# Channel attention in a four-layer network: the softmax denominators are inverted with Ln, Exp and a Newton step

## The chip, the cores and the metric

The kernel runs on one core of a Trainium2 chip. Each engine of the core has its own instruction stream: TensorE (PE) multiplies matrices into PSUM, VectorE (DVE) and ScalarE (ACT) work on SBUF and PSUM, GpSimd (POOL) on SBUF, and SyncE (SP) issues transfers. Streams meet only at semaphores. The metric is the device time of one execution in microseconds, the median of several runs.

## The reference

The network has four layers, each `x + attention(norm(x)) + ffn(norm(x))` on 8 x 512 tokens of width 128. The change touches the attention of layer 2, in which a token's 16 heads attend over their own 64 channels, so every token has 16 score matrices of 64 x 64:

```
Q = (x @ Wq + bq).reshape(b, s, 16, 64) / 8
K = (x @ Wk + bk).reshape(b, s, 16, 64)
V = (x @ Wv + bv).reshape(b, s, 16, 64)
scores = einsum('bshq,bshk->bshqk', Q, K)     # masked where k > q
w = softmax(scores, axis=-1)
out = einsum('bshqk,bshk->bshq', w, V).reshape(b, s, 1024) @ Wo + bo
```

## The kernel before

`l2_attention` goes over 64 halves: 32 tiles of 128 tokens, and in each the first and then the second 8 heads. Tokens lie on partitions; a row of 512 elements holds 64 channels of 8 heads. Two sets of buffers (`slots`) alternate between halves, each with four PSUM banks: Q, V, the numerators (NUM, where K is also projected first) and the denominators (DEN).

A half is cut into 12 units of keys: eight of 4 keys, then four of 8 keys. A unit has fewer query columns the later its keys are, because of the mask, and its sizes are 2048, 1920, 1792, 1664, 1536, 1408, 1280, 1152, and then 2048, 1536, 1024, 512 elements. A unit u passes through six stages:

- `difference` (L1657, GpSimd): key minus a bound per query, into E. Five E buffers.
- `scores` (L1681, VectorE): E times Q, which lies in PSUM.
- `exp` (L1641, ScalarE): one activation for each key of the unit.
- `dens` (L1580, TensorE): E added into DEN by transposing matmuls.
- `times_v` (L1690, VectorE): EV = E times V, which lies in PSUM. Three EV buffers.
- `nums` (L1580, TensorE): EV added into NUM.

The order of all engines is one list, written out by step (L1534 to L1544). In step j of a half, each engine does `scores` and `exp` of the unit before the current one, `dens` and `times_v` of the one before that, and so on; each engine takes from the list only what is its own, in that order. Into this list the epilogue of the half before and the prologue of the next half are put:

- epilogue: in step 2 `inverse` (L1695, VectorE: the reciprocal of DEN into `inv`), in step 4 `quotient` (L1703, VectorE: NUM times `inv` into `out`), in step 5 `out` (TensorE, the product with Wo, into DEN's bank), in step 6 `add` (L1709, VectorE).
- prologue: in step 5 the projections (`k_mm`, `q_mm`, `v_mm`, TensorE), in step 6 `copies` (ScalarE: keys, K and R, L1628 to L1631) and `least` (L1669, a scan on VectorE), in step 7 `most` (the other scan) and `spread` (L1635, ScalarE), in step 8 `bound` (L1676, a predicated copy on VectorE).

`least` waits for R of `copies`. The first `difference` of a half waits for its `bound`; a `difference` also waits for `dens` and `times_v` of the unit five before it (its buffer). `out` waits for `quotient`, and so does the K projection two halves on. ScalarE gets a table load in front of an activation whose function the loaded table lacks; in this function all of ScalarE's work is Exp, Copy and Relu.

Of the kernel before, what the change touches and what calls it, by code (L numbers as in the profile page):

```python
# [10 lines left out]
ACT = mybir.ActivationFunctionType  # L11
ALU = mybir.AluOpType
# [892 lines left out]
def window_mask(c, ctx, name):  # L905
# [19 lines left out]
    out=(("PE", 1.88),), x_add=(("DVE", 0.28),), f_mm=(("PE", 0.57),), f_ev=(("ACT", 1.3),), f_turn=(("PE", 0.57),), f_norm=(("DVE", 4.8),),  # L925
# [539 lines left out]
def l2_attention(c, ins, x, xnT, wo):  # L1465
    H, C = 16, 64
    HH, HALVES = H // 2, 2 * TILES
# [7 lines left out]
    with ExitStack() as ctx:  # L1475
        sb = lambda name, shape, dt=F32: c.sb(ctx, name, shape, dt)
        w = lambda n: ins["L2_attn_" + n]
        own, pown = c.dve_own, c.pool_own
# [54 lines left out]

        stages = (("difference", 0), ("scores", 1), ("exp", 1), ("dens", 2), ("times_v", 2), ("nums", 3))  # L1534
        prologue = lambda g: [[("k_mm", g), ("q_mm", g), ("v_mm", g)], [("copies", g), ("least", g)], [("most", g), ("spread", g)], [("bound", g)]]
        epilogue = lambda g: {2: ("inverse", g), 4: ("quotient", g), 5: ("out", g), 6: ("add", g)}
        order, total = [s for step in prologue(0) for s in step], HALVES * U
        for step in range(total + U):
            g, j = divmod(step, U)
            order += [(name, step - lag) for name, lag in stages if 0 <= step - lag < total]  # L1540
            if g and j in epilogue(g - 1):
                order.append(epilogue(g - 1)[j])
            if 5 <= j < 9 and g + 1 < HALVES:
                order += prologue(g + 1)[j - 5]  # L1544
        nth = ordinals(order)
        (k_mm, q_mm, v_mm, copied, least, laid, bounds, differences, scaled, exped, den_mm, ev, num_mm, quotients, out_mm, added) = (
            c.sem("l2a_" + n) for n in ("k_mm", "q_mm", "v_mm", "copied", "least", "laid", "bounds", "differences", "scaled", "exped", "den_mm", "ev",
                                       "num_mm", "quotients", "out_mm", "added"))
        last = lambda g: g * U + U - 1
        Q_BANK, V_BANK, NUM, DEN = range(4)  # L1550

# [67 lines left out]
        def act(e):  # L1619
            for name, it in order:  # L1620
# [15 lines left out]
                elif name == "exp":  # L1636
# [4 lines left out]
                        i = e.activation(E[:, k, 0:seen(k0 + k)], E[:, k, 0:seen(k0 + k)], ACT.Exp)  # L1641
                    i.then_inc(exped)

        def pool(e):
            for name, it in order:
                if name == "difference":
                    sl, k0, nk, n = unit(it)
                    shape = [P, nk, n // HH, HH]
                    E = by_query(Es[it % EB], nk, n)
                    if it >= EB:  # L1650
                        e.wait_ge(den_mm, nth["dens", it - EB])
                        e.wait_ge(ev, nth["times_v", it - EB])
                    if it % U == 0:
                        e.wait_ge(bounds, nth["bound", it // U])
                    keys = sl["K"][:, k0 * HH:(k0 + nk) * HH].rearrange("p (k h) -> p k h", h=HH)
                    bound = sl["X"][:, 0:n].rearrange("p (q h) -> p q h", h=HH)
                    e.tensor_tensor(E, keys.unsqueeze(2).to_broadcast(shape), bound.unsqueeze(1).to_broadcast(shape), ALU.subtract).then_inc(differences)  # L1657

        def dve(e):
            for name, it in order:  # L1660
# [21 lines left out]
                elif name == "times_v":  # L1682
                    sl, k0, nk, n = unit(it)
                    e.wait_ge(exped, nth["exp", it])
                    if it % U == 0:
                        e.wait_ge(v_mm, nth["v_mm", it // U])
                    if it >= VB:
                        e.wait_ge(num_mm, nth["nums", it - VB])
                    values = c.ps[:, sl["bank"] + V_BANK, k0 * HH:(k0 + nk) * HH].rearrange("p (k h) -> p k h", h=HH)
                    e.tensor_tensor(by_query(Vs[it % VB], nk, n), by_query(Es[it % EB], nk, n),  # L1690
                                    values.unsqueeze(2).to_broadcast([P, nk, n // HH, HH]), ALU.mult).then_inc(ev)
                elif name == "inverse":
                    sl = slots[it % 2]
                    e.wait_ge(den_mm, nth["dens", last(it)])
                    e.reciprocal(sl["inv"][:, :], c.ps[:, sl["bank"] + DEN, :]).then_inc(own.up())  # L1695
                    inverted = own.n
                elif name == "quotient":
                    sl = slots[it % 2]
                    e.wait_ge(own.sem, inverted)
                    e.wait_ge(num_mm, nth["nums", last(it)])  # L1700
                    if it >= 2:
                        e.wait_ge(out_mm, nth["out", it - 2])
                    e.tensor_tensor(sl["out"][:, :], c.ps[:, sl["bank"] + NUM, :], sl["inv"][:, :], ALU.mult).then_inc(quotients)  # L1703
                elif name == "add":
                    i, s = divmod(it, 2)
                    e.wait_ge(out_mm, nth["out", it])
                    if it:
                        e.wait_ge(added, nth["add", it - 1])
                    e.tensor_tensor(x[:, i, :], x[:, i, :], c.ps[:, 4 * s + DEN, 0:P], ALU.add).then_inc(added)  # L1709
# [720 lines left out]
```

## Time and profile before

| | |
|---|---|
| median of 3 runs | 10652.31 us (10651.83 to 10658.29) |
| profiled execution | 10642.5 us, its span 10641.3 us |
| PE busy | 9061.7 us, 85% of the span |
| DVE busy | 8466.9 us, 80% |
| ACT busy | 4765.9 us, 45% |
| POOL busy | 3871.1 us, 36% |
| mean granted TensorE clock | 0.916 |
| layer 2's channel attention | about 6030 to 9267 us of the span |

The profile is of one execution. Shares of the whole span mix four layers with different limits, so what the change is worth has to be read in the stretch of the channel attention, 64 nearly equal halves. A row's duration is an instruction's own; instructions on one engine that don't depend on each other overlap a little, so that the next start is some 0.09 us ahead of the end. A wait inside an instruction (for a memory port, say) is in its duration and not among the waits.

### The profile page before, as it was taken

The numbers are of one execution on the slowest core, as the hardware profiler recorded it, in microseconds if no ns is written. First come the engines' busy times: TensorE is split into PE (matmuls) and PEld (weight loads), VectorE is DVE, ScalarE is ACT, GpSimd is POOL, SyncE is SP. The second block draws the span as 40 slices with busy tenths as digits, with TensorE's granted clock in tenths as the row PEclk, the third lists the DMA queues.
The fourth block names the chain that finished last, engine by engine and source line by source line (L and its number), as shares of the span: only waits on it lengthen the run. The fifth ranks groups of instructions, "written<-read, shape, count | busy, mean of one in ns | idle before, by whom it ended". The sixth has DMA issues, their size and how long they took to land. (4 is left out here: it accounts for less than half of the span.)

```text
span 10641.3 us, 230549 instructions
## 1 busy us (share of the span) xinstructions
PE 9061.7 (85%) x100183; PEld 6522.0 (61%) x100183; DVE 8466.9 (80%) x11259; ACT 4765.9 (45%) x9155; POOL 3871.1 (36%) x1555
## 2 busy tenths in 40 slices
PE   7975788799999999999999488888888888779977
PEld 5642222466666666666666377777777777746525
DVE  6677787788887877887888599999999999877532
ACT  5631332355555555555555244444444444312232
POOL 0000000222222322222223288888888888600000
PEclk9975787899999999999999699999999999889978
DMA  0000000111111111111111000000000000144300
GB/s 10 1 3 4 0 0 0 41 26 25 40 26 38 29 36 27 26 38 28 26 26 29 10 1 1 1 1 1 1 1 1 1 1 1 25 85 95 80 4 10
DMA packets 160386, 213.17 MB, mean 20 GB/s; under 512 B 52283, under 2 KB 76745, under 8 KB 158540
## 3 DMA queue, kind: packets, MB, share of 16 engines
q1 hardware_dynamic: 159372, 198.42, 8.1%
q8 instruction: 787, 12.89, 0.5%
q14 instruction: 227, 1.86, 0.1%
HBM read 100.77 MB, written 3.15 MB: 10 GB/s over the span
## 5 line engine op out<-in xcount | busy, mean ns | idle before, releaser
L1657 POOL TENSOR_TENSOR E<-K,X 128x2048 f32<-128x2048 f32 (+9 forms) x768 | 2722.9, 3577 | 671.0 <-DVE EV L1690 345.9
L1346 POOL TENSOR_TENSOR B<-raw,rot 128x512 f32<-128x512 f32 x768 | 1144.0, 1512 | 2788.8 <-DVE raw L1384 2788.8
L1641 ACT ACTIVATE E<-E 128x512 f32<-128x512 f32 (+63 forms) x4096 | 1355.0, 407 | 1683.9 <-DVE E L1681 1683.9
L1580 PE MATMUL ps<-ident,E 128*128 128x128 f32 (+15 forms) x10240 | 1377.5, 290 | 448.8 <-ACT E L1641 447.4
L1580 PEld LDWEIGHTS ps<-ident,E 128*128 128x128 f32 (+15 forms) x10240 | 1183.3, 138 | 551.1 <-ACT E L1641 508.7
L1681 DVE TENSOR_TENSOR E<-E,ps 128x2048 f32<-128x2048 f32 (+9 forms) x768 | 1317.5, 1715 | 6.5 <-POOL E L1657 6.5
L1690 DVE TENSOR_TENSOR EV<-E,ps 128x2048 f32<-128x2048 f32 (+9 forms) x768 | 1307.8, 1703 | 0.1
L1580 PE MATMUL ps<-ident,EV 128*128 128x128 f32 (+15 forms) x10240 | 1295.3, 280 | 0.0
L1580 PEld LDWEIGHTS ps<-ident,EV 128*128 128x128 f32 (+15 forms) x10240 | 1151.4, 134 | 31.9
L108 PE MATMUL ps<-qkv,xsT 128*128 128x512 f32 (+1 forms) x3072 | 1109.8, 604 | 57.4 <-ACT kT L1310 42.0
L1184 PE MATMUL ps<-ident,A 128*128 128x128 f32 x3072 | 712.7, 278 | 19.6 <-issue 9.8
L1184 PE MATMUL ps<-ident,B 128*128 128x128 f32 x3072 | 707.4, 276 | 2.8 <-issue 2.8
L113 PE MATMUL ps<-ident,E 128*128 128x128 f32 x4352 | 592.6, 281 | 48.8 <-ACT E L1292 31.8
L108 PEld LDWEIGHTS ps<-qkv,xsT 128*128 128x128 f32 (+1 forms) x3072 | 360.2, 164 | 405.7 <-issue 325.6
L113 PEld LDWEIGHTS ps<-ident,E 128*128 128x128 f32 x4352 | 494.0, 144 | 161.2 <-issue 89.1
L1390 DVE TENSOR_TENSOR A<-raw,rot 128x1024 f32<-128x1024 f32 x384 | 576.9, 1502 | 1.0
L1384 DVE TENSOR_TENSOR raw<-raw,inv 128x1024 f32<-128x1024 f32 x384 | 557.9, 1453 | 17.8 <-DVE inv L901 0.4
L1299 ACT ACTIVATE B<-ps 128x1024 f32<-128x1024 f32 x384 | 392.3, 1022 | 383.3 <-PE ps L108 381.9
L1184 PEld LDWEIGHTS ps<-ident,A 128*128 128x128 f32 x3072 | 439.1, 143 | 112.8 <-issue 100.1
L1373 DVE TENSOR_REDUCE ss<-B 128x16 f32<-128x1024 f32 x384 | 451.2, 1197 | 64.1 <-ACT B L1299 64.0
L1184 PEld LDWEIGHTS ps<-ident,B 128*128 128x128 f32 x3072 | 440.0, 143 | 55.5 <-issue 55.2
L1316 ACT ACTIVATE V<-ps 128x1024 f32<-128x1024 f32 x192 | 196.7, 1025 | 575.4 <-PE ps L108 369.5
(389 smaller groups left out, 15060.7 us busy)
## 6 DMA issues: line engine op xcount, KB each, us to landing
V<-V SPq DMA_DIRECT2D x1440, 64.0 KB, 2.3
spread<-l2f_rows SPq DMA_DIRECT2D x128, 512.0 KB, 8.7
qkv<-in_L_ffn_Wqkv SPq DMA_DIRECT2D x6, 1536.0 KB
wo<-in_L_ffn_Wo SPq DMA_DIRECT2D x6, 512.0 KB
rot<-in_rotary SPq DMA_DIRECT2D x24, 128.0 KB
wo<-in_L_attn_Wo SPq DMA_DIRECT2D x128, 4.0 KB
wd<-in_L_ffn_w_down SPq DMA_DIRECT2D x2, 1024.0 KB, 15.9
out<-x SPq DMA_DIRECT2D x1, 2048.0 KB
```

Of the source, the lines that this page charges most:

```text
L108: return c.pe.matmul(out, lhsT, rhs, start=start, stop=stop, skip_group_check=True)
L113: return c.pe.transpose(out, in_, c.ident[0:k, 0:k])
L1184: i = e.matmul(c.ps[:, bk + h // 4, (h % 4) * P:(h % 4 + 1) * P], sl[term][:, j, 2 * h:2 * h + 2, :].rearrange("p a d -> p (a d)"), c.iden ...
L1346: i_ = e.tensor_tensor(sl["B"][:, j, :, o:o + 32], sl["raw"][:, j, :, i:i + 32], w["rot"][:, 2 + j, t, o:o + 32].unsqueeze(1).to_broadcast ...
L1373: e.tensor_reduce(ss[:, j, :], B[:, j, :, :], AX.X, ALU.add).then_inc(own.up())
L1384: e.tensor_tensor(raw[:, j, :, :], raw[:, j, :, :], inv[:, j, :].unsqueeze(2).to_broadcast([P, HEADS, HD]), ALU.mult).then_inc(unit)
L1390: e.tensor_tensor(A[:, j, :, :], raw[:, j, :, :], w["rot"][:, j, t, :].unsqueeze(1).to_broadcast([P, HEADS, HD]), ALU.mult).then_inc(cosines)
L1580: i = c.pe.matmul(c.ps[0:r, sl["bank"] + bank, q:q + P], by_key(buf, nk, n)[:, k, q:q + r], c.ident[:, :], start=k0 + k == 0 and q == 0, s ...
L1641: i = e.activation(E[:, k, 0:seen(k0 + k)], E[:, k, 0:seen(k0 + k)], ACT.Exp)
L1657: e.tensor_tensor(E, keys.unsqueeze(2).to_broadcast(shape), bound.unsqueeze(1).to_broadcast(shape), ALU.subtract).then_inc(differences)
L1681: e.tensor_tensor(E, E, c.ps[:, sl["bank"] + Q_BANK, 0:n].unsqueeze(1).to_broadcast([P, nk, n]), ALU.mult).then_inc(scaled)
L1690: e.tensor_tensor(by_query(Vs[it % VB], nk, n), by_query(Es[it % EB], nk, n), values.unsqueeze(2).to_broadcast([P, nk, n // HH, HH]), ALU. ...
```

## The change

The denominators' inverse r = 1/d is no longer taken by VectorE's reciprocal. In a new step `logs` ScalarE computes exp(-ln d) from DEN in PSUM into `inv`. VectorE then multiplies that seed by d (into `out`, used as scratch) and makes one Newton step: inv = (s*d - 2) * s, which is -1/d to second order; the quotient carries the sign. `inverse` moves from step 2 to a place behind the seed: `logs` in step 3, `inverse` in step 4, `quotient` 5, `out` 6, `add` 7, and the next half's prologue starts in step 6 and not in step 5.

```diff
-        epilogue = lambda g: {2: ("inverse", g), 4: ("quotient", g), 5: ("out", g), 6: ("add", g)}
+        epilogue = lambda g: {3: ("logs", g), 4: ("inverse", g), 5: ("quotient", g), 6: ("out", g), 7: ("add", g)}
...
-            if 5 <= j < 9 and g + 1 < HALVES:
-                order += prologue(g + 1)[j - 5]
+            if 6 <= j < 10 and g + 1 < HALVES:
+                order += prologue(g + 1)[j - 6]
...
+                elif name == "logs":
+
+                    sl = slots[it % 2]
+                    e.wait_ge(den_mm, nth["dens", last(it)])
+                    if it >= 2:
+                        e.wait_ge(quotients, nth["quotient", it - 2])
+                    e.activation(sl["inv"][:, :], c.ps[:, sl["bank"] + DEN, :], ACT.Ln).then_inc(c.act_own.up())
+                    e.wait_ge(c.act_own.sem, c.act_own.n)
+                    e.activation(sl["inv"][:, :], sl["inv"][:, :], ACT.Exp, scale=-1.0).then_inc(seeded)
...
                 elif name == "inverse":
                     sl = slots[it % 2]
-                    e.wait_ge(den_mm, nth["dens", last(it)])
-                    e.reciprocal(sl["inv"][:, :], c.ps[:, sl["bank"] + DEN, :]).then_inc(own.up())
+
+                    e.wait_ge(seeded, nth["logs", it])
+                    if it >= 2:
+                        e.wait_ge(out_mm, nth["out", it - 2])
+                    e.tensor_tensor(sl["out"][:, :], sl["inv"][:, :], c.ps[:, sl["bank"] + DEN, :], ALU.mult).then_inc(own.up())
+                    e.wait_ge(own.sem, own.n)
+                    e.scalar_tensor_tensor(sl["inv"][:, :], sl["out"][:, :], -2.0, sl["inv"][:, :], ALU.add, ALU.mult).then_inc(own.up())
                     inverted = own.n
                 elif name == "quotient":
                     sl = slots[it % 2]
                     e.wait_ge(own.sem, inverted)
                     e.wait_ge(num_mm, nth["nums", last(it)])
-                    if it >= 2:
-                        e.wait_ge(out_mm, nth["out", it - 2])
-                    e.tensor_tensor(sl["out"][:, :], c.ps[:, sl["bank"] + NUM, :], sl["inv"][:, :], ALU.mult).then_inc(quotients)
+                    e.scalar_tensor_tensor(sl["out"][:, :], c.ps[:, sl["bank"] + NUM, :], -1.0, sl["inv"][:, :], ALU.mult, ALU.mult).then_inc(quotients)
```

## Rows read from the trace of the kernel before

**Rows 1.** Windows, channel attention: us, busy PE, PEld, DVE, ACT, POOL, clock.
```profile
6030.00:9270.00 3240.00, 2785.11 (x21600) 2466.67 (x21600) 3121.31 (x1921) 1526.34 (x4353) 2723.35 (x770) 0.94 0.00 1
```

**Rows 2.** Waits, 6030 to 9270: who for whom, us in total, times, longest.
```profile
POOL E L1657 <- DVE EV L1690: 345.9, 253, 4.1
...
DVE least L1669 <- ACT R L1631: 110.1, 64, 11.0
```

**Rows 3.** VectorE's groups by shape: times, busy us, mean ns, idle before, releaser.
```profile
L1695 DVE RECIPROCAL inv<-ps 128x512 f32<-128x512 f32 x64 | 214.6, 3354 | 2.4 <-PE ps L1580 2.4
...
L1669 DVE TENSOR_TENSOR_SCAN most<-lo,keys 128x512 f32<-128x512 f32 x64 | 148.2, 2315 | 0.0
...
L1433 DVE SCALAR_TENSOR_TENSOR H<-ps,b,PT 128x512 f32<-128x512 f32 x96 | 71.4, 744 | 29.6 <-ACT PT L1334 29.6
...
L2277 DVE SCALAR_TENSOR_TENSOR low<-w,low 128x512 f32<-128x512 f32 x2 | 1.4, 691 | 0.1
```

**Rows 4.** Timeline of VectorE, one half: start us, duration us, instruction, wait before.
```profile
8049.94 1.34 DVE L1690 TENSOR_TENSOR EV<-E,ps 128x1152 f32<-128x1152 f32 x1
...
8066.64 3.36 DVE L1695 RECIPROCAL inv<-ps 128x512 f32<-128x512 f32 x1
8069.91 1.97 DVE L1681 TENSOR_TENSOR E<-E,ps 128x1792 f32<-128x1792 f32 x1
...
8077.57 0.69 DVE L1703 TENSOR_TENSOR out<-ps,inv 128x512 f32<-128x512 f32 x1
...
8081.63 1.62 DVE L1681 TENSOR_TENSOR E<-E,ps 128x1408 f32<-128x1408 f32 x1
...
8084.83 0.29 DVE L1709 TENSOR_TENSOR x<-x,ps 128x128 f32<-128x128 f32 x1
8086.39 1.23 DVE L1669 TENSOR_TENSOR_SCAN least<-hi,keys 128x512 f32<-128x512 f32 x1 [1.27 <-ACT R L1631]
...
8090.44 1.85 DVE L1669 TENSOR_TENSOR_SCAN most<-lo,keys 128x512 f32<-128x512 f32 x1
...
8094.85 2.50 DVE L1676 COPY_PREDICATED X<-R,most 128x512 f32<-128x512 int32 x1
8096.96 2.51 DVE L1681 TENSOR_TENSOR E<-E,ps 128x2048 f32<-128x2048 f32 x1
...
8100.65 1.75 DVE L1681 TENSOR_TENSOR E<-E,ps 128x1536 f32<-128x1536 f32 x1
...
8116.09 3.36 DVE L1695 RECIPROCAL inv<-ps 128x512 f32<-128x512 f32 x1
```

**Rows 5.** Timeline of GpSimd, the same half; x7 are seven differences in a row.
```profile
8051.42 25.93 POOL L1657 TENSOR_TENSOR E<-K,X 128x2048 f32<-128x2048 f32 x7 [2.88 <-DVE EV L1690]
8077.81 2.64 POOL L1657 TENSOR_TENSOR E<-K,X 128x1152 f32<-128x1152 f32 x1 [0.46 <-DVE EV L1690]
...
8087.73 6.73 POOL L1657 TENSOR_TENSOR E<-K,X 128x1536 f32<-128x1536 f32 x2 [1.35 <-PE ps L1580]
```

**Rows 6.** Line 1384 in layer 1: count, duration ns least/median/most, first and last start.
```profile
L1384 DVE TENSOR_TENSOR raw<-raw,inv x384: 1207/1226/2309, 1963.9 to 5850.0; 128x1024 f32<-128x1024 f32 x192
```

**Rows 7.** Timeline of ScalarE in layer 3's softplus, Exp (L639) and Ln (L641).
```profile
10154.39 0.63 ACT L639 ACTIVATE t<-t 16x512 f32<-16x512 f32 x1
10155.03 1.28 ACT L641 ACT_TABLE_LOAD   x1
10156.33 0.72 ACT L641 ACTIVATE L<-t,ones 16x512 f32<-16x512 f32 x1
```

**Rows 8.** Timeline of ScalarE, same half as rows 4: unit 2's exponentials.
```profile
8071.91 1.94 ACT L1641 ACTIVATE E<-E 128x448 f32<-128x448 f32 x4 [5.30 <-DVE E L1681]
```

**Rows 9.** GpSimd's group of 1280 elements, the seventh in a run: busy us, mean ns.
```profile
L1657 POOL TENSOR_TENSOR E<-K,X 128x1280 f32<-128x1280 f32 x64 | 187.9, 2936 | 0.0
```

**Rows 10.** Timeline of TensorE, same half: `out`, and the next dens behind the projections.
```profile
8081.20 1.06 PE L108 MATMUL ps<-wo,out 128*128 128x128 f32 x8
...
8086.11 1.53 PE L1580 MATMUL ps<-ident,E 128*128 128x128 f32 x12
```

More of the change, by code:

```diff
@@ L1542, in l2_attention @@
                 order.append(epilogue(g - 1)[j])
-            if 5 <= j < 9 and g + 1 < HALVES:
-                order += prologue(g + 1)[j - 5]
+            if 6 <= j < 10 and g + 1 < HALVES:
+                order += prologue(g + 1)[j - 6]
         nth = ordinals(order)
-        (k_mm, q_mm, v_mm, copied, least, laid, bounds, differences, scaled, exped, den_mm, ev, num_mm, quotients, out_mm, added) = (
+        (k_mm, q_mm, v_mm, copied, least, laid, bounds, differences, scaled, exped, den_mm, ev, num_mm, seeded, quotients, out_mm, added) = (
             c.sem("l2a_" + n) for n in ("k_mm", "q_mm", "v_mm", "copied", "least", "laid", "bounds", "differences", "scaled", "exped", "den_mm", "ev",
-                                       "num_mm", "quotients", "out_mm", "added"))
+                                       "num_mm", "seeded", "quotients", "out_mm", "added"))
         last = lambda g: g * U + U - 1
```

## Prediction, made before the changed kernel was built or run

> **What bounds the kernel now.** I read the page first: VectorE's denominators are inverted in the stretch from slice 23 to slice 34, where VectorE's digit is 9, TensorE's mostly 8, GpSimd's 8 and ScalarE's 4. Then the windows view of that stretch, 6030 to 9270 us [rows 1]: of 3240 us VectorE is busy 3121, TensorE 2785, GpSimd 2723, ScalarE 1526. VectorE has the work, so the next view is the waits of the stretch [rows 2]. VectorE's only recurring wait is before the scan `least`, for ScalarE's R: 110.1 us in 64 halves, 11.0 of them in the first, so 1.57 us in each of the other 63. GpSimd waits much more for VectorE (345.9 us) than VectorE for it. VectorE sets the pace, and what a half of a token tile (one pass of twelve units) costs is VectorE's instructions plus its few stalls.
>
> Then the groups by shape [rows 3] and one half of VectorE in order of time [rows 4]. It lasts 49.45 us from reciprocal to reciprocal (8066.64 to 8116.09). Two stalls are in it: 1.27 us before `least` and a longer `most`, 1.85 us where the same scan `least` took 1.23. Over all halves they are larger: 1.57 for the wait and 2.315 us for `most` [rows 2, 3]. So the mean half is 49.45 + 0.30 + 0.47 = 50.22 us. I use that mean for the comparison.
>
> Why is `most` longer? GpSimd is in the middle of its differences, two in a row from 8087.73 to 8094.46 [rows 5], while it stands still during `least`. `most` at 8090.44 begins in the first of the two and ends at 8092.29. VectorE's products raw<-raw,inv in another stage, both inputs in SBUF, show the same spread beside GpSimd: 1.207 us at least, 2.309 at most [rows 6]. A product with one input in PSUM is not stretched: the scores at 8069.91, in the midst of GpSimd's longest run (8051.42 to 8077.35), take 1.97 us for 1792 elements, 1.10 ns each, and those at 8081.63, mostly beside GpSimd at rest, 1.62 for 1408, 1.15 ns. I read this as one engine waiting for the other's whole instruction when both read two SBUF operands. The Trainium skill states it so: SBUF — State Buffer, section Who interferes with whom, says that a VectorE instruction with two SBUF inputs contends with a GpSimd instruction that reads SBUF, and that the one that issues second fully blocks. The trace agrees (1.85 against 1.23 us). It speaks against this change, which puts such an instruction where GpSimd works without a pause.
>
> **The change part by part**, per half, slots from start to start.
>
> Removed: the reciprocal's slot, 8066.64 to 8069.91, is 3.27 us [rows 4].
>
> Added on VectorE: the product of inv and the denominators in PSUM. The quotient, one SBUF and one PSUM input of the same size, took 0.69 [rows 4]; the next instruction depends on it, so 0.73. The Newton step, scalar_tensor_tensor with both inputs in SBUF, 0.69 (0.691 for low<-w,low [rows 3]), slot 0.60. The quotient becomes scalar_tensor_tensor: 0.744 for H<-ps,b,PT against 0.69 [rows 3, 4], so +0.05. Instructions alone: -3.27 + 0.73 + 0.60 + 0.05 = -1.89 us.
>
> Added on ScalarE: Ln and Exp with their tables. In softplus Exp and Ln don't share a table: between them stands a load of 1.28 us with 0.01 or 0.02 us on either side [rows 7]. The Exp behind Ln needs its own table back. The chain after the exponentials of unit 2 is load 1.28, Ln 0.61 (by Exp's 0.63; the Ln of 0.72 reads a bias), load 1.28, Exp 0.63 and four gaps: 3.86 us. ScalarE is half idle, and the exponentials of unit 3, held up by this, take at most the 1.94 us of unit 2 [rows 8] and are done before VectorE multiplies them behind the Newton step and one more scores; what counts is when the seed is there.
>
> To place both waits I count from the end of `bound`, to which the order now ties GpSimd. `bound` moves behind times_v of unit 7, and GpSimd's first difference of the next half, which so far started 0.14 us after that times_v (8049.94 + 1.34 to 8051.42), waits for `bound`: start 0.1. GpSimd then runs seven differences in 25.93 us without a pause [rows 5], the seventh (2.94 us [rows 9]) from 23.1 to 26.06. VectorE: scores of unit 9 starts effectively 0.15 before the end of `bound` (8096.96 + 2.51 less 2.28 at 1.11 ns an element, against 8094.85 + 2.50), then 15.44 us to the slot of the old reciprocal (8100.65 to 8116.09), where unit 2's scores now start: 15.29. They and the next three take 7.66 (8069.91 to 8077.57): VectorE arrives at 22.95. Unit 2's exponentials end 3.94 after their scores start [rows 4, 8], at 19.23, and the seed is there at 23.09. Wait for the seed: 0.15. The product runs 23.1 to 23.8, and **the Newton step is issued at 23.83, 0.7 us after GpSimd's seventh difference began**. It waits until 26.06: 2.23 us. Bounds of this term: 0 and 2.94 us, the whole difference. I take 2.23 because both chains are counted from one event.
>
> Moved: the prologue of the next half, `out` and `add` come one step later. `least` waits for R, behind unit 6's exponentials now instead of unit 5's. So far R was done, and `least` began, 4.76 us after scores 5 began (8081.63 to 8086.39); unit 6 is shorter by 0.16 in scores and 0.11 in exponentials: 4.49. VectorE has 3.20 us of work in that time (it had 3.49): wait 1.29. TensorE must have the products for R by then. Its `out` used to start 3.63 us after the quotient [rows 4, 10]; now only a dens of 12 and a nums of 16 matmuls stand between the last times_v and it, 3.6 us at most by the 1.53 of twelve [rows 10], so it is no later. So 1.29 replaces 1.57; bounds 1.29 and 1.87 (if half the halves have 1.27, a mean of 1.57 gives the others 1.87). `most`: GpSimd's 1024-element difference (2.35 us, by 2.94 for 1280) waits for the dens behind the projections. In the half shown the difference so released began 1.34 us after `least` (8087.73), so this one is over at 3.7; `most` came 4.05 us after `least` and now comes after 3.78, as the unit's work between them is 0.27 shorter. No wait, by little: 1.20 instead of 1.85 in this half, -0.65. Bounds 0 and 1.1 of wait.
>
> Sum for the half shown: 49.45 - 1.89 + 0.15 + 2.23 + 0.02 - 0.65 = 49.31 us. Against the mean of 50.22: -0.91, over 63 halves -57 us. The last half has no cover: 3.86 + 0.73 + 0.69 stand where 3.40 stood, +2. Total **-55 us**. The profiled execution took 10642.5 us (span 10641.3), 9.8 below the median of the runs shown, so it would become 10587, and the median 10652.3 becomes 10597. TensorE (2785 / 64 = 43.5 us a half [rows 1]) and GpSimd (42.5) still fit into 49.3.
>
> **Rivals.**
>
> *The Newton step slips past the seventh difference's start.* If VectorE is 0.7 us earlier relative to GpSimd than I count, the step goes in between two differences, and 2.23 us a half stay won: 63 x 2.23 = 140 more, 10457 us. For it: 0.7 us is little against a chain of 23. Against: both ends are tied to `bound`. A wrong reading of the stall (no waiting for whole instructions) gives the same time.
>
> *The seed is late* (slower). If ScalarE's chain is over 2.2 us longer, the Newton step is issued after 26.06, behind the eighth difference (2.64 us [rows 5]), and leaves at 29.30 instead of 26.66. That is +2.64 a half, -0.91 + 2.64 = +1.73, 63 x 1.73 + 2 = +111: 10763 us. It decides from that point on, at once and in full. Against it: the 0.02 us gaps around the loads in rows 7, where each activation also waits for the one before. The Trainium skill, ScalarE: Activation LUTs, section What ACT_TABLE_LOAD costs, puts a drain of some 1.38 us beside every load; two of them would be 2.76 us and make this case true. No such gap is in rows 7, and the trace doesn't agree with it.
>
> *The scans' stalls stay as they are on average.* Then -1.89 + 0.15 + 2.23 = +0.49 a half, +33: 10685. It needs GpSimd to be in an instruction at `most` and a slower TensorE at `least`. Half of that gives no measurable change, about 10655.
>
> *The change doesn't do what it says*: Exp finds its function in Ln's table and the loads vanish. Then the seed comes early, but VectorE is at its product only 0.15 us sooner: still about 10590.
>
> **How the numbers follow.** Forecast and the last rival 0.48; step slips in 0.19; half the stalls stay 0.15; all stay 0.10; late seed 0.08. Measurable is about 0.2%, 21 us. Faster 0.67, same 0.15, slower 0.18. The range reaches from the second case to the stalls that stay, 10455 to 10685. The forecast's own range is 10560 to 10630.
>
> **What would show it.** In the changed kernel's VectorE rows: scalar_tensor_tensor inv<-out,inv with a mean near 2.9 us, where 0.69 means that it slipped in; `most` near 1.2 to 1.5; the wait of `least` near 1.3; the wait before the product near 0.1. On ScalarE two loads a half. If the Newton step has 0.69, I had the phase wrong; if the wait for the seed is over 2 us, the late seed is true; if `most` still has 2.3, the third rival.

## The result: 2.3% slower, and the profile after

| | before | after |
|---|---|---|
| median | 10652.07 us (10648.04 to 10658.29, 4 runs) | 10899.75 us (10892.96 to 10904.47, 4 runs) |
| profiled execution | 10642.5 us, span 10641.3 | 10895.2 us, span 10893.9 |
| DVE busy | 8466.9 us | 8590.7 us |
| ACT busy | 4765.9 us | 5009.2 us |
| POOL busy | 3871.1 us | 3753.5 us |

The ratio is 1.0229, 95% interval 1.0216 to 1.0242. The forecast was 10597 us in a range of 10455 to 10685: wrong in sign and outside the range.

The removal itself worked, yet VectorE's busy time grew by 124 us. So something that VectorE now runs takes far longer than its work. First the windows view of the kernel after, channel attention (us, busy PE, PEld, DVE, ACT, POOL, granted clock), to set against [rows 1]:

```profile
6030.00:9520.00 3490.00, 2814.80 (x21601) 2459.34 (x21601) 3259.05 (x1988) 1767.95 (x4609) 2601.32 (x770) 0.94 0.00 1
```

VectorE has 138 us more than before in this stretch, GpSimd 122 us less, ScalarE 242 us more. GpSimd's work is the same, so its instructions wait less inside themselves than they did, while VectorE, with less work, is busy for longer. The waits view of the same stretch, for [rows 2]:

```profile
POOL E L1667 <- DVE X L1686: 497.5, 64, 186.4
...
POOL E L1667 <- DVE EV L1700: 253.6, 64, 4.2
DVE least L1679 <- ACT R L1631: 184.5, 64, 10.9
...
DVE x L1722 <- PE ps L108: 24.0, 50, 2.2
...
DVE out L1708 <- ACT inv L1652: 5.1, 1, 5.1
```

GpSimd now waits 4.9 us a half for `bound` ((497.5 - 186.4) / 63): it is tied to VectorE as forecast. The wait before `least` has grown from 1.57 to (184.5 - 10.9) / 63 = 2.76 us. The wait before `add` is new, 24.0 / 63 = 0.38 us. The product hardly waits for its seed at all: one row, 5.1 us, and that is in the last half. The groups by shape on VectorE, for [rows 3]:

```profile
L1710 DVE SCALAR_TENSOR_TENSOR inv<-out,inv 128x512 f32<-128x512 f32 x64 | 320.8, 5013 | 2.2
...
L1679 DVE TENSOR_TENSOR_SCAN most<-lo,keys 128x512 f32<-128x512 f32 x64 | 119.4, 1866 | 0.0
...
L1708 DVE TENSOR_TENSOR out<-inv,ps 128x512 f32<-128x512 f32 x64 | 44.0, 688 | 9.2 <-ACT inv L1652 5.1
```

Here is the loss. The Newton step, 0.69 us of work, takes 5.01 us on average, more than the reciprocal's 3.35 and its own product added. The line view of L1710 (duration in ns: least, median, most; first and last start) shows how it is spread:

```profile
L1710 DVE SCALAR_TENSOR_TENSOR inv<-out,inv x64: 692/5245/5290, 6124.3 to 9511.8; 128x512 f32<-128x512 f32 x64
```

Instance by instance there are three values only: 5.2 us in 59 halves, 2.65 us in 4, and 0.69 us in the last half, where GpSimd is done. The timeline of VectorE has both kinds in neighbouring halves (start, duration, instruction, wait before):

```profile
8072.49 0.69 DVE L1708 TENSOR_TENSOR out<-inv,ps 128x512 f32<-128x512 f32 x1
8073.22 2.66 DVE L1710 SCALAR_TENSOR_TENSOR inv<-out,inv 128x512 f32<-128x512 f32 x1
...
8087.56 1.23 DVE L1679 TENSOR_TENSOR_SCAN least<-hi,keys 128x512 f32<-128x512 f32 x1 [1.30 <-ACT R L1631]
...
8096.16 2.48 DVE L1686 COPY_PREDICATED X<-R,most 128x512 f32<-128x512 int32 x1
...
8121.79 0.69 DVE L1708 TENSOR_TENSOR out<-inv,ps 128x512 f32<-128x512 f32 x1
8122.51 5.25 DVE L1710 SCALAR_TENSOR_TENSOR inv<-out,inv 128x512 f32<-128x512 f32 x1
8127.69 1.74 DVE L1691 TENSOR_TENSOR E<-E,ps 128x1536 f32<-128x1536 f32 x1
```

And GpSimd's differences in these two halves, its timeline (x8 are eight in a row):

```profile
8049.52 28.85 POOL L1667 TENSOR_TENSOR E<-K,X 128x2048 f32<-128x2048 f32 x8 [4.94 <-DVE X L1686]
...
8098.81 28.40 POOL L1667 TENSOR_TENSOR E<-K,X 128x2048 f32<-128x2048 f32 x8 [4.95 <-DVE X L1686]
```

In the second half the run of eight ends at 8127.21, and the Newton step, issued at 8122.51, ends 0.55 us later. It stood out the rest of the seventh difference, some 2.1 us, and all of the eighth, some 2.6 us (it was 2.64 in [rows 5]). In the first half it ended at 8075.88, behind the seventh, and there GpSimd's run is the longer one, 28.85 against 28.40 us: the eighth waited for it. So at the end of the seventh difference, where both engines want to start, GpSimd's eighth went first in 59 of 63 halves.

One more view, TensorE's timeline in a typical half with a stall of 5.26 us (from 7098.64), then windows over the same matmuls and over those of the half in which the step took 2.66:

```profile
7107.37 2.82 PE L1580 MATMUL ps<-ident,E 128*128 128x128 f32 x12 [4.00 <-ACT E L1641]
7109.98 3.62 PE L1580 MATMUL ps<-ident,EV 128*128 128x128 f32 x16
7113.40 1.10 PE L108 MATMUL ps<-wo,out 128*128 128x128 f32 x8
```

```profile
7107.37:7113.40 6.03, 6.03 (x29) 5.74 (x29) 6.03 (x5) 2.44 (x7) 5.90 (x2) 0.50 0.01 3
8079.35:8082.46 3.11, 3.11 (x28) 3.04 (x29) 3.11 (x3) 0.96 (x3) 2.98 (x1) 1.00 0.00 0
```

While VectorE stood, TensorE had nothing to add up, for 4.00 us. The granted clock of the work behind that idle time is 0.50, the lower of TensorE's two levels (1.2 and 2.4 GHz): the 12 matmuls take 2.82 us where twelve took 1.53 in [rows 10]. In the other half the idle time was 1.40 us and the clock 1.00. So one stall is paid twice, on VectorE and then as late matmuls: in the typical half `add` waits 0.61 us and `least` 3.09.

### The profile page after: what moved, and what is told of

Read it like the earlier page. It is cut to its first block and busy times, and to the rows that moved or that the text cites. A ratio compares the mean times of both kernels' runs of the same rounds, so it can differ in the third digit from the quotient of the medians.

```text
span 10893.9 us, 230993 instructions
## 1 busy us (share of the span) xinstructions
PE 9091.7 (83%) x100183; PEld 6513.1 (60%) x100183; DVE 8590.7 (79%) x11323; ACT 5009.2 (46%) x9411; POOL 3753.5 (34%) x1555
## 5 line engine op out<-in xcount | busy, mean ns | idle before, releaser
L1667 POOL TENSOR_TENSOR E<-K,X 128x2048 f32<-128x2048 f32 (+9 forms) x768 | 2600.9, 3422 | 1030.0 <-DVE X L1686 497.5
L1580 PE MATMUL ps<-ident,E 128*128 128x128 f32 (+15 forms) x10240 | 1343.9, 285 | 657.5 <-ACT E L1641 657.5
L1580 PEld LDWEIGHTS ps<-ident,E 128*128 128x128 f32 (+15 forms) x10240 | 1142.6, 136 | 793.7 <-ACT E L1641 760.9
L1580 PE MATMUL ps<-ident,EV 128*128 128x128 f32 (+15 forms) x10240 | 1331.3, 285 | 0.0
L1580 PEld LDWEIGHTS ps<-ident,EV 128*128 128x128 f32 (+15 forms) x10240 | 1179.3, 137 | 31.4
```

The lines of the kernel that those rows point to most:

```text
L1580: i = c.pe.matmul(c.ps[0:r, sl["bank"] + bank, q:q + P], by_key(buf, nk, n)[:, k, q:q + r], c.ident[:, :], start=k0 + k == 0 and q == 0, s ...
```

## The experiments

Unless another base is named, each diff is against the kernel after. "Newton step" is its scalar_tensor_tensor. A half is the mean distance between starts of `least`: before (9191.2 - 6035.8) / 63 = 50.09 us, after (9439.0 - 6046.2) / 63 = 53.85. Experiments with an interval were timed in three rounds; the others are one execution each, to be read against before in the same session, between 10633.5 and 10667.5 us. A difference of 10 or 20 us between runs of different sessions says little.

**The two SBUF operands taken away** (e1). The product goes into the denominators' own PSUM bank, so that the Newton step has one input in PSUM:

```diff
-                    e.tensor_tensor(sl["out"][:, :], sl["inv"][:, :], c.ps[:, sl["bank"] + DEN, :], ALU.mult).then_inc(own.up())
+                    e.tensor_tensor(c.ps[:, sl["bank"] + DEN, :], sl["inv"][:, :], c.ps[:, sl["bank"] + DEN, :], ALU.mult).then_inc(own.up())
...
-                    e.scalar_tensor_tensor(sl["inv"][:, :], sl["out"][:, :], -2.0, sl["inv"][:, :], ALU.add, ALU.mult).then_inc(own.up())
+                    e.scalar_tensor_tensor(sl["inv"][:, :], c.ps[:, sl["bank"] + DEN, :], -2.0, sl["inv"][:, :], ALU.add, ALU.mult).then_inc(own.up())
```

> The product s*d is written back into DEN's PSUM bank and the Newton step reads it from there, so that it has one SBUF input. Instructions, order, ScalarE's part and results are otherwise those of the changed kernel. Theory A: the loss is the Newton step's stall behind GpSimd's differences (5.01 us mean where 0.69 is its own work) and what this stall sets off on TensorE and at the scans. Then the step takes 0.70, the half falls from 54.0 us to about 47.1 (the halves of the changed kernel in which the step took 2.65 lasted 49.1 and 49.3, less 2.0 more), 63 x 6.9 = 435 us: about 10465. Rival B: the loss is ScalarE's detour through two table loads, or the later prologue. Then the step is short but the time stays above 10800.

10468.9 us (10467.71 to 10474.65) against 10633.48 for before: ratio 0.9847, 0.9831 to 0.9863. The line view:

```profile
L1710 DVE SCALAR_TENSOR_TENSOR inv<-ps,inv x64: 691/691/692, 6109.7 to 9086.4; 128x512 f32<-128x512 f32 x64
```

The same arithmetic on the same engine, in the same place, takes 0.691 us every time, and 431 us of the kernel after are gone. The whole loss comes with the Newton step's second SBUF input and what that stall sets off, not with Ln, Exp, the tables or the order. This version is faster than both kernels.

**The order alone** (e2): reciprocal and plain quotient in the new order (the lines that put them back are left out here).

```diff
-        epilogue = lambda g: {3: ("logs", g), 4: ("inverse", g), 5: ("quotient", g), 6: ("out", g), 7: ("add", g)}
+        epilogue = lambda g: {4: ("inverse", g), 5: ("quotient", g), 6: ("out", g), 7: ("add", g)}
```

> The order of the changed kernel with the reciprocal and the plain quotient of before: no logs, no product, no Newton step; the reciprocal stands in step 4. It separates the moved order from the new arithmetic. Theory A: a VectorE slot of 3.27 us at this place costs as much as product and Newton step did where the latter took 2.65 (0.73 + 2.58 = 3.31). Half 49.1 us, against 50.22 before: about 10585. Rival B, the later prologue is to blame: 10800 or more. Rival C, the order makes no difference: 10652.

10613.64 us (10601.42 to 10636.86), ratio 0.9982 (0.9971 to 0.9994). The order is no part of the loss. It brings a little, less than the forecast for it: the half is 49.88 us, `most` 1.71 and the wait before `least` 1.94 us on average. TensorE's timeline shows why in such a half: idle behind the reciprocal for 2.98 us, and then slower, as in 39 of 63 halves (1.63 to 2.72 us for the twelve matmuls).

```profile
7566.07 1.97 PE L1580 MATMUL ps<-ident,E 128*128 128x128 f32 x12 [2.98 <-ACT E L1641]
7567.83 3.18 PE L1580 MATMUL ps<-ident,EV 128*128 128x128 f32 x16
```

**ScalarE's detour taken away** (e4): Copy for Ln and for Exp, so no table is loaded; what they compute is then no inverse.

```diff
-                    e.activation(sl["inv"][:, :], c.ps[:, sl["bank"] + DEN, :], ACT.Ln).then_inc(c.act_own.up())
+                    e.activation(sl["inv"][:, :], c.ps[:, sl["bank"] + DEN, :], ACT.Copy).then_inc(c.act_own.up())
...
-                    e.activation(sl["inv"][:, :], sl["inv"][:, :], ACT.Exp, scale=-1.0).then_inc(seeded)
+                    e.activation(sl["inv"][:, :], sl["inv"][:, :], ACT.Copy).then_inc(seeded)
```

> Ln and Exp of logs are each replaced by Copy, so both table loads vanish and the seed is there 2.57 us sooner; what it holds is no logarithm or inverse. Theory A: VectorE reaches the product only some 0.1 us sooner, so nothing else changes: the Newton step has its stall, total within 20 us of 10900. Rival B, ScalarE's detour carries the loss: 10750 or less.

10891.52 us (before: 10633.48), the Newton step 5.33 us on average, passed in all 63 halves. 128 table loads (164 us of ScalarE) cost the kernel nothing. But here the step ends with GpSimd's eighth difference however early the seed is, so this run can't say what the loads cost without the stall. In e1 the product waits (8.9 - 5.0) / 63 = 0.06 us a half for its seed.

**Is it readiness?** (e3) GpSimd's eighth difference has all it waits for before the seventh ends, so it may simply be first in line. Here it also waits for the exponentials of unit 3, which end 1.1 us before the seventh difference does:

```diff
+                    if it % U == 7:
+                        e.wait_ge(exped, nth["exp", it - 4])
```

> The changed kernel, in which GpSimd's eighth difference (unit 7) waits also for the exponentials of unit 3. These end about 1 us after the Newton step is issued and 1 us before the seventh difference ends, so GpSimd loses no time by it. Theory A1: who gets the operands when the seventh difference ends is decided by which of the two next instructions was ready first; the eighth difference was ready 0.8 us before the Newton step and passes it in 59 of 63 halves, while at the scan most (which always came in) GpSimd's next became ready after the scan. Then the Newton step takes 2.65 us in nearly all halves, and the half 49.2: about 10595. Rival A2: a scalar_tensor_tensor loses against a following difference whatever the order. Then it still takes 5.2 and the time stays at 10900.

10876.64 us (10862.65 to 10907.67), ratio to before 1.0235 (1.0208 to 1.0262). Newton steps:

```profile
L1712 DVE SCALAR_TENSOR_TENSOR inv<-out,inv x64: 691/5236/5300, 6106.0 to 9497.1; 128x512 f32<-128x512 f32 x64
```

60 of 63 are passed. The difference was ready about 1 us after the Newton step was issued, and still went first.

**Is it the moment?** (e5) The Newton step as an item of its own behind the scores of step 5 (unit 4). It is then issued 2.3 us after the seventh difference begins, 1.5 us later than in after, and about 0.6 us before that difference ends:

```diff
+            for name, lag in stages:
+                if 0 <= step - lag < total:
+                    order.append((name, step - lag))
+                if name == "scores" and g and j == 5:
+                    order.append(("newton", g - 1))
```

> The Newton step alone is moved behind the scores of unit 4, so that it is issued some 2.4 us later, about 0.5 us before the seventh difference ends instead of 2.1. Nothing else differs from the changed kernel. So far a scan that was issued 0.8 to 1.7 us ahead of that end came in each time, and a Newton step 2.1 us ahead hardly ever. Theory T (it depends on how long before the end the instruction is issued): it comes in, takes 0.69 + 0.5 = 1.2 us, the half falls to some 47.7, total about 10500. Theory F (it depends on the instruction's form, or on what GpSimd runs next): it waits for the eighth difference too, 0.69 + 0.5 + 2.6 = 3.8 us, total about 10670.

10639.89 us (before: 10651.3). Line view:

```profile
L1716 DVE SCALAR_TENSOR_TENSOR inv<-out,inv x64: 691/3722/3778, 6137.0 to 9261.4; 128x512 f32<-128x512 f32 x64
```

Passed again in 59 of 63 halves: a step that is issued 0.6 us ahead of the edge doesn't come in either. The waiting ahead is shorter by the 1.5 us that it came later, and 260 us of the loss come back. The half is 49.75 us, `least` waits 1.30 and `most` takes 1.22 again, since unit 4's scores now go ahead of the stall and TensorE is fed.

**Is it the form of the instruction?** (e6, e7) In before, `most` was held up by the first of GpSimd's pair only, in all 62 halves with such a pair. So the Newton step's place is given to a plain product (which leaves out the subtraction of 2; the quotient's factor is then 1.0), then to a scan.

```diff
+                    e.tensor_tensor(sl["inv"][:, :], sl["out"][:, :], sl["inv"][:, :], ALU.mult).then_inc(own.up())
```

> In place of the Newton step a plain tensor_tensor product inv = out * inv, both inputs in SBUF, same tiles, same place; the subtraction of 2 is left out. Theory F (scalar_tensor_tensor as a form loses): 2.7 us in each half, total about 10600. Theory T, or any that ties the stall to place and neighbours: 5.2 us, total 10900.

10876.33 us, median 5.248 us, mean 4.93; 57 of 63 passed.

```diff
+                    e.tensor_tensor_scan(sl["inv"][:, :], sl["out"][:, :], sl["inv"][:, :], 0.0, ALU.add, ALU.max).then_inc(own.up())
```

> In place of the Newton step a tensor_tensor_scan over the same two tiles, same place, so what it computes is no inverse. Alone such a scan takes 1.22 us, 0.53 more than the Newton step. Theory F (a scan comes in, a scalar_tensor_tensor doesn't): 2.1 + 1.1 = 3.2 us in each half, total about 10640. Theory T: 5.8 us, total about 10930.

10916.5 us; median 5.772, that is 4.55 us of waiting ahead of its 1.22; 61 of 63 passed. Form isn't it. The converse, on the kernel before: a scalar_tensor_tensor with two SBUF inputs issued just ahead of `most` (e8), beside GpSimd's pair of differences.

```diff
+                    if name == "most":
+                        e.scalar_tensor_tensor(sl[name][:, :], start[:, :], 0.0, sl["keys"][:, :], ALU.add, op).then_inc(own.up())
+                        e.wait_ge(own.sem, own.n)
```

> The kernel before, with one instruction more: a scalar_tensor_tensor over lo and keys, both in SBUF, is issued just where most is issued, and most follows it and overwrites what it wrote. It stands 0.8 to 1.7 us ahead of the end of GpSimd's 1536-element difference, and the 1024-element one follows that without a pause. Theory F: it is passed by the 1024-element difference in nearly each half and takes 0.69 + 1.1 + 2.3 = 4.1 us on average; most behind it then finds GpSimd at rest. Theory T: it comes in like the scan so far and takes 1.2 to 2.2 us, and most behind it is the one that may wait.

10817.76 us (before: 10651.3). Groups by shape:

```profile
L1672 DVE TENSOR_TENSOR_SCAN most<-lo,keys 128x512 f32<-128x512 f32 x64 | 206.8, 3232 | 2.2
...
L1670 DVE SCALAR_TENSOR_TENSOR most<-lo,keys 128x512 f32<-128x512 f32 x64 | 107.1, 1673 | 0.0
```

The added instruction is not passed: 1.67 us, it waits for the rest of the pair's first difference and comes in. `most`, right behind it, then waits for the second. The engines take turns here. So the place decides, not the form: behind the first of a pair VectorE comes in, behind the seventh of a run of eight it nearly never does.

**A pause for GpSimd at the end of the seventh** (e9). The eighth difference is released by the eighth dens matmul of unit 3 (`part` is a new semaphore):

```diff
+                    if bank == DEN and u % U == 3 and k == 1:
+                        i.then_inc(part)
...
+                    if it % U == 7:
+                        e.wait_ge(part, it // U + 1)
```

> The changed kernel, in which GpSimd's eighth difference (unit 7) waits also for the eighth matmul of unit 3's dens. By the rows of the changed kernel that is some 1.9 us after the Newton step is issued and 0.2 us before the seventh difference ends. Where most came in, GpSimd's next became ready some 0.5 us before its turn; in e3_next_ready_late, where the Newton step lost, 1.1 us before. Theory L (an instruction that is ready early enough before the end of the one ahead of it keeps GpSimd's place, a later one doesn't): the Newton step takes 2.65 us in nearly all halves, total 10595 to 10620. Rival P (the place or the two differences' shapes decide, not readiness): 5.2 us and 10880.

10571.87 us (before: 10638.66). GpSimd's timeline, VectorE's, and the line view:

```profile
8048.37 25.81 POOL L1672 TENSOR_TENSOR E<-K,X 128x2048 f32<-128x2048 f32 x7 [4.93 <-DVE X L1691]
8074.35 2.87 POOL L1672 TENSOR_TENSOR E<-K,X 128x1152 f32<-128x1152 f32 x1 [0.17 <-PE ps L1581]
```

```profile
8072.06 2.66 DVE L1715 SCALAR_TENSOR_TENSOR inv<-out,inv 128x512 f32<-128x512 f32 x1
```

```profile
L1715 DVE SCALAR_TENSOR_TENSOR inv<-out,inv x64: 691/2670/2717, 6104.7 to 9188.0; 128x512 f32<-128x512 f32 x64
```

All 63 between 2.63 and 2.72. The forecast's own case at last: the half is 49.09 us, or 49.19 without the first two distances, which are irregular in every run of this kernel (forecast 49.31), `least` waits 1.30 (1.29), `most` takes 1.33 (1.20). A pause of 0.17 us in GpSimd's run is worth (53.85 - 49.09) x 63 = 300 us. But it is a pause, so the run doesn't yet tell a late release from an idle port. Two releases a little earlier, by the fourth matmul (e13) and by the first (e14), leave no pause:

```diff
+                    if bank == DEN and u % U == 3 and k == 0:
+                        i.then_inc(part)
```

> As e9_next_ready_at_end, but GpSimd's eighth difference is released by the fourth matmul of unit 3's dens, which by the rows of e9 ends some 0.5 us before the seventh difference does; in e9 the release came 0.17 us after that end, so GpSimd stood still when the Newton step came in, and nothing was said on who comes first where both are ready. With 0.5 us this is the case of most in the kernel before. Theory L (what became ready only some half us before the end doesn't keep GpSimd's place, what was ready 1.1 us before does): the Newton step takes 2.65 us in nearly all halves, total 10560 to 10600. Rival P (VectorE comes in only if nothing of GpSimd is ready at the end; at most something else decides): 5.2 us, 10880.

10876.54 us (before: 10639.32); 59 of 63 at 5.2:

```profile
L1715 DVE SCALAR_TENSOR_TENSOR inv<-out,inv x64: 693/5234/5294, 6102.3 to 9496.5; 128x512 f32<-128x512 f32 x64
```

```diff
+                        if bank == DEN and u % U == 3 and k == 0 and q == 0:
+                            i.then_inc(part)
```

> The same with the release by the first matmul of unit 3's dens, some 0.8 to 0.9 us before the seventh difference ends: between e13 (0.5) and e3_next_ready_late (1.1, Newton step 5.05 us). Theory L: the border lies between 0.5 and 1.1 us, so this run may show either or a mixture, but not a longer Newton step than e3 nor a shorter one than e13. Rival P: 5.2 us as in e3.

10926.49 us (before: 10639.32); 62 of 63 at 5.2. A difference that was ready only 0.4 to 0.5 us ahead (e13) or 0.8 us ahead (e14) passes as surely as one that was ready all along.

**A pause ahead of the seventh** (e15). The seventh difference waits for the seed of the half before; the eighth follows it with no pause.

```diff
+                    if it % U == 6 and it > U:
+                        e.wait_ge(seeded, nth["logs", it // U - 1])
```

> The changed kernel, in which GpSimd's seventh difference (unit 6) waits also for the seed. The seed is there when the sixth difference ends, or some 0.1 us later, so that the seventh begins after a short pause and the eighth follows it without one, as the 1024-element difference followed the 1536-element one where most came in; in layer 1 too GpSimd's products come in pairs after a pause, and VectorE's came in behind the first of a pair in most cases. Theory R (VectorE comes in behind the first instruction of a run of GpSimd, but not behind a later one): the Newton step takes 2.8 us, total 10570 to 10620. Rival (the run's length has no part in it): 5.3 us, 10880 to 10900.

10618.42 us (before: 10667.53):

```profile
L1712 DVE SCALAR_TENSOR_TENSOR inv<-out,inv x64: 692/2844/2853, 6138.0 to 9233.1; 128x512 f32<-128x512 f32 x64
```

GpSimd's timeline in one half, the seventh and the eighth behind their pause:

```profile
6927.41 5.92 POOL L1669 TENSOR_TENSOR E<-K,X 128x1280 f32<-128x1280 f32 x2 [0.15 <-ACT inv L1652]
```

63 of 63 come in behind the seventh, though GpSimd's eighth was ready and followed with no pause. Half 49.28 us. The pause was 0.08 to 0.20 us. The moment of issue isn't the reason: here the step was issued 0.58 to 0.59 us after the seventh began, in e4 0.57 to 0.68 us after it, and there it was passed 63 times out of 63. So the pause counts: behind the first difference after a pause VectorE gets its turn, behind the seventh of an unbroken run it nearly never does.

**The place in the run, and the remedy, in the old order** (e10, e11). Epilogue and prologue back to the steps of before (`logs` in 2, `inverse` in 3), with the PSUM product of e1 and without it:

```diff
+        epilogue = lambda g: {2: ("logs", g), 3: ("inverse", g), 4: ("quotient", g), 5: ("out", g), 6: ("add", g)}
...
+            if 5 <= j < 9 and g + 1 < HALVES:
+                order += prologue(g + 1)[j - 5]
```

> e1_psum_product (the Newton step has one SBUF input) in the order of the kernel before: logs in step 2, inverse in step 3, the rest and the prologue where they were. Theory: with no stall in the Newton step the place doesn't matter much; bound no longer holds GpSimd up, but most meets the 1536-element difference again (0.6 to 1.1 us). 50.22 less 1.89 to 2.8 us a half: 10475 to 10535, within 0.6% of e1_psum_product. Rival: ScalarE's 3.9 us fit less well here and the product waits over 1 us for the seed: 10550 or more.

10488.95 us (10484.1 to 10501.74), ratio 0.9865 (0.9845 to 0.9884). Newton step 0.692 us; `most` is 2.06 us, where e1's is 1.50, and the half 47.69 us, where e1's is 47.43. In these two profiled executions the new order is worth 0.3 us a half; in the times it is not clear of noise, since the intervals of the two ratios overlap.

> The changed kernel's arithmetic, product and Newton step in SBUF, in the order of the kernel before (logs in step 2, inverse in step 3). By the rows of before the Newton step is then issued near the border of GpSimd's fifth and sixth difference, two whole differences ahead of the end of the run of seven. Theory S (GpSimd keeps going as long as its next instruction is ready, so the wait lasts to the end of the run): 6 to 7 us in most halves, the half some 54, total about 10900. Rival O (it is passed by one difference at most): under 4.5 us, total about 10750 or less.

10792.58 us:

```profile
L1710 DVE SCALAR_TENSOR_TENSOR inv<-out,inv x64: 692/3578/6774, 6110.8 to 9408.7; 128x512 f32<-128x512 f32 x64
```

Of 63, 12 take 0.7 to 0.8 us, 22 take 3.4 to 3.7, and 29 take 6.3 to 6.8. Instance by instance, the step was issued at the very end of the fifth difference in 21 halves and early in the sixth in 42. Behind the fifth it came in 12 times and was passed 9 times; behind the sixth it came in 22 times and was passed 29 times. All 29 came in behind the seventh, where GpSimd had nothing ready; 20 of them had been passed once, 9 twice. Neither case that was forecast is this one. It also limits what e15 says: inside an unbroken run VectorE isn't always left out, at these two edges it was about every second time.

**TensorE kept busy** (e12). How much of the loss is TensorE's clock? 34 transposes of the identity, into a bank that nobody reads then, fill its idle time; the Newton step is left as it is.

```diff
+            if g and g < HALVES and j == 5:
+                order.append(("fill", g - 1))
...
+                elif name == "fill":
+                    e.wait_ge(scaled, nth["scores", last(it)])
+                    for _ in range(34):
+                        c.pe.matmul(c.ps[:, slots[it % 2]["bank"] + Q_BANK, 0:P], c.ident[:, :], c.ident[:, :], start=True, stop=True,
+                                    is_transpose=True, skip_group_check=True)
```

> The changed kernel with 34 transposes of the identity on TensorE, some 3.7 us, between unit 2's nums and unit 4's dens, where it stood idle for 4.0 us while VectorE was stalled; they go to a Q bank that nobody reads until it is overwritten. Theory C: the long stop lowers TensorE's granted clock, the dens and nums behind it take 2.8 and 3.5 us instead of 1.5 and 1.9, and so R and least come late (2.76 us of wait instead of 1.30). With the gap filled the wait of least goes to about 1.3 to 1.5 and the total falls by 60 to 90 us to about 10825. Rival: the wait of least has another cause, and the total stays within 20 us of 10900 or rises.

10725.08 us (before: 10638.66), with the Newton step unchanged at a mean of 5.09 us. TensorE's timeline, its window, and the waits:

```profile
7136.48 3.87 PE L1614 MATMUL ps<-ident 128*128 128x128 f32 x34
7140.62 1.53 PE L1582 MATMUL ps<-ident,E 128*128 128x128 f32 x12 [0.27 <-ACT E L1648]
```

```profile
7140.62:7143.73 3.11, 3.11 (x28) 3.04 (x29) 3.11 (x3) 0.96 (x3) 2.98 (x1) 1.00 0.00 0
```

```profile
DVE least L1686 <- ACT R L1638: 85.0, 63, 3.0
...
DVE x L1729 <- PE ps L108: 2.2, 1, 2.2
```

The clock behind the fill is 1.00, twelve matmuls take 1.53 us, `least` waits 85.0 / 63 = 1.35, `most` takes 1.35, and `add` waits once. More work on TensorE makes the kernel faster: the half is 51.61 us, 2.24 less than in after. That parts the 4.76 us a half between after and e9: 2.52 us (159 of 300 us) are the longer stall itself, with (5.09 - 2.64) = 2.45 in the Newton step, and the other 2.24 us (141 us) come from TensorE's clock behind it. The whole times differ by 175 us, but 27 of these lie ahead of this stretch (`least` starts first at 6019.6, not 6046.2), in layers that the filling doesn't touch.

## Why the prediction was wrong, point by point

The time was predicted at 10597 us and is 10899.75. By its steps:

- **Phase of the two engines (when the one issues, seen from the other): right.** `bound` releases GpSimd (8096.16 + 2.48, start at 8098.81), and the Newton step is issued 0.7 to 0.9 us after the seventh difference begins; forecast 0.7. "Slips past the seventh's start" didn't happen.
- **ScalarE's chain: right.** Forecast 3.86 us. Its timeline, from the first load to the end of Exp, gives 3.83:

```profile
8117.92 1.28 ACT L1650 ACT_TABLE_LOAD   x1
8119.22 0.60 ACT L1650 ACTIVATE inv<-ps 128x512 f32<-128x512 f32 x1
8119.83 1.28 ACT L1652 ACT_TABLE_LOAD   x1
8121.12 0.63 ACT L1652 ACTIVATE inv<-inv 128x512 f32<-128x512 f32 x1
```

  The gaps at the loads are 0.01 to 0.02 us. The wait for the seed is (9.2 - 5.1) / 63 = 0.07 us, forecast 0.15. The drain of some 1.38 us that the Trainium skill (ScalarE: Activation LUTs, What ACT_TABLE_LOAD costs) puts beside a load is not in this trace; its 1283 ns for the load itself are.
- **Instructions alone: right.** Product 0.688 (0.69), quotient as scalar_tensor_tensor 0.678 (forecast 0.744), Newton step by itself 0.69 where it has no rival.
- **"It waits until 26.06: 2.23 us": the step that failed.** The mechanism, a wait for whole instructions, was right; the bound "0 and 2.94 us, the whole difference" was not. It took for granted that VectorE gets its turn at the next edge, the end of the instruction that GpSimd is in. The wait was for that difference and, in 59 of 63 halves, for the next one too. The mean duration is (320.8 - 0.69) / 63 = 5.08 us where 2.92 was forecast: +2.16 a half. The eighth difference stood in the forecast, but only as the price of a late seed.
- **`least` 1.29: right where the stall was as forecast** (1.30 in the half at 8073), and 1.30 again on average in e9 and e5, and in e12's median half. In after it is 2.76: +1.47, since TensorE's idle time, and with it the granted clock of 0.50, was not in the forecast. It said that TensorE is "no later".
- **`most` 1.20:** 119.4 / 64 = 1.87, +0.67; between `most` of before and the forecast. The reason is TensorE again: with the same stall and TensorE kept busy (e12) it takes 1.35. e9 has 1.33.
- **`add`:** no wait forecast, 0.38.

The sum with these terms: 49.31 + 2.16 + 1.47 + 0.67 + 0.38 - 0.08 (seed) = 53.91 us, and the half is 53.85, or 54.04 without the first two distances. Against before it is (53.85 - 50.09) x 63 = 237 of the 253 us between the two profiled executions. 10 of the rest lie ahead of this stretch (`least` starts first at 6046.2, not 6035.8), in layers that the change doesn't touch.

The rival "the seed is late" gave +2.64 us for a wait behind the eighth difference. The price of that wait was about that of the truth (+2.16), the cause another: no lateness is needed for it. Its total, 10763 us, was still 137 short, as it had no part for TensorE either.

**What stays open.** Shown: the second SBUF input (e1), who goes first behind the seventh of an unbroken run (after, e3, e5, e13, e14), the pauses (e9, e15), TensorE's part (e12). Not shown is what decides at an edge inside an unbroken run: behind the seventh VectorE was passed nearly always, behind the fifth and sixth about half the time (e11). GpSimd's being ready 0.4 to 1.2 us ahead, the moment of issue and the form of VectorE's instruction are excluded as the reason behind the seventh; what in GpSimd differs behind a pause wasn't measured.

## What to carry to other kernels

Give a VectorE instruction that runs beside a busy GpSimd at least one operand in PSUM: here one changed operand turned 2.3% slower into 1.5% faster than before. If that can't be, take the end of GpSimd's unbroken run as the upper bound of its wait, not the next edge, or break that run with a short pause at the right place. And follow a stall on to TensorE: where it stood idle for 4 us here, the matmuls behind it ran at the lower clock, and that was nearly half of the loss against e9.

## What the runs showed of the hardware

- The Trainium skill, SBUF — State Buffer, section Who interferes with whom, has the ports that VectorE shares with GpSimd as an exclusive lock, held for a whole instruction. The traces agree: the stalled step ended 0.55 us behind the end of one of GpSimd's differences in each of 63 halves (after). That the one which issues second blocks, as the prediction has it from that section of the Trainium skill, they don't bear out at the edge: in e3 the eighth difference was released 1 us after the step was issued and went first in 60 of 63 halves.
- Behind the seventh of a run of eight, GpSimd's next instruction passed the waiting VectorE one in 59 (after), 60 (e3), 59 (e13) and 62 (e14) of 63 cases; after a pause of GpSimd ahead of the seventh, in none of 63 (e15). Behind the fifth and the sixth it passed it in 9 of 21 and 29 of 51 cases (e11).
- A waiting VectorE instruction can be passed twice: 9 times in e11, up to 6.77 us for 0.69 of work.
- TensorE's granted clock was 0.50 in the 6 us behind 4.00 us of idle time and 1.00 behind 1.40 us; extra matmuls in the gap kept it at 1.00 and took 2.24 us off the half (e12).
- 128 table loads of 1.28 us each cost nothing in a kernel in which the Newton step's stall covers them (10891.52 without them, e4, against 10899.75 us); what they cost without the stall, no run shows.
